# Attention in one-tile periods, with the first slab's loads in the stage before, self loops in the first products and the output bias tile by tile

**Profile.** How to read it: one execution, slowest core, us unless ns; L and a number is a source line. 1 busy time by engine, 2 the same in 40 slices (tenths; PEclk the granted TensorE clock), 3 DMA queues, 4 the chain that set the end, 5 groups by cost and what they waited for, 6 DMA issues and landing times.

```text
span 1573.9 us, 22136 instructions
## 1 busy us (share of the span) xinstructions
PE 1424.1 (90%) x8974; PEld 858.4 (55%) x8974; DVE 939.8 (60%) x1445; ACT 558.5 (35%) x966; POOL 90.4 (6%) x79
## 2 busy tenths in 40 slices
PE   7469999999994687589999999999999999799999
PEld 6458888788883444354444444445444444344444
DVE  7789999899995756335774575454235412342322
ACT  1156665555542323273112311231126222332322
POOL 3010101011000500000000010000110000000000
PEclk9779999999996799889999999999999999799999
DMA  7234333243335433240000010001221022515301
GB/s 275 88 109 137 125 124 119 98 156 123 102 115 191 169 108 128 87 139 27 10 1 1 0 54 0 0 1 51 77 61 54 27 75 67 207 59 192 111 1 54
DMA packets 69967, 138.61 MB, mean 88 GB/s; under 512 B 9698, under 2 KB 22114, under 8 KB 68324
## 3 DMA queue, kind: packets, MB, share of 16 engines
q1 hardware_dynamic: 67220, 125.99, 23.6%
q0 software_dynamic: 1280, 5.77, 1.3%
q10 hardware_dynamic: 1360, 5.38, 0.9%
HBM read 83.80 MB, written 53.31 MB: 87 GB/s over the span
## 4 chain that ended last, share of the span: by engine, by line
PE 51%; DVE 4%; ACT 1%; issue 1%; DMA 0%; SPq 0%; ACTq 0%; DVEq 0%
PE banks L1732 25%; PE banks L1694 13%; PE banks L1802 10%; PE banks L1645 1%; DVE dis L1983 1%; DVE count_max L1984 1%; PE banks L1690 1%; DVE h_gcn_t L1944 0%; ACT h_gcn_t L1568 0%; PE banks L1779 0%; DMA tiles<-x_dram 0%; DVE w_parts L1874 0%; PE banks L1669 0%; ACT h_gcn L1471 0%; DVE tiles L2062 0%
## 5 line engine op out<-in xcount | busy, mean ns | idle before, releaser
L1732 PE MATMUL banks<-g,count 128*128 128x512 f16 x1024 | 229.2, 381 | 0.5 <-DVE tiles L1953 0.5
L1732 PE MATMUL banks<-count,g 128*128 128x512 f16 x1024 | 227.0, 383 | 0.0
L1694 PE MATMUL banks<-w_parts,h_parts 128*128 128x512 f16 x960 | 217.2, 385 | 6.6 <-issue 3.7
L1802 PE MATMUL banks<-g,part 128*128 128x512 f16 x768 | 166.1, 379 | 0.1
L1732 PEld LDWEIGHTS banks<-count,g 128*128 128x128 f16 x1024 | 100.5, 99 | 120.5 <-issue 4.3
L1732 PEld LDWEIGHTS banks<-g,count 128*128 128x128 f16 x1024 | 100.3, 98 | 114.7 <-issue 2.2
L1694 PEld LDWEIGHTS banks<-w_parts,h_parts 128*128 128x128 f16 x960 | 91.8, 99 | 127.0 <-issue 18.9
L659 DVE TENSOR_TENSOR x_sb<-eb_parts,x_sb 128x4096 f16<-128x4096 f16 x64 | 146.1, 2283 | 0.0
L909 PE MATMUL bias_ps<-x_sb 128*128 128x256 f16 x1024 | 125.7, 277 | 8.1 <-DVE bias L669 6.0
L1802 PEld LDWEIGHTS banks<-g,part 128*128 128x128 f16 x768 | 75.1, 98 | 91.0 <-DVE g L1926 0.6
L909 PEld LDWEIGHTS bias_ps<-x_sb 128*128 128x128 f16 x1024 | 100.9, 99 | 30.5 <-DVE x_sb L659 7.3
(11 more groups left out here) (287 smaller groups left out, 1958.7 us busy)
## 6 DMA issues: line engine op xcount, KB each, us to landing
weight_dram<-w_new SPq DMA_DIRECT2D x64, 256.0 KB, 2.4
count<-weight_dram SPq DMA_DIRECT2D x29, 512.0 KB, 7.0
tiles<-x_dram SPq DMA_DIRECT2D x48, 256.0 KB, 3.4
qk_dram<-stage SPq DMA_DIRECT2D x64, 128.0 KB, 1.9
qk<-qk_dram SPq DMA_DIRECT2D x8, 1024.0 KB, 7.1
x_dram<-tiles SPq DMA_DIRECT2D x32, 256.0 KB, 2.8
count<-in_x SPq DMA_DIRECT2D x4, 1024.0 KB, 11.0
h<-in_x SPq DMA_DIRECT2D x16, 256.0 KB, 3.4
```

Source lines behind the costliest of these rows:

```text
L1694: mm = pe.matmul(out, m.h_parts[:, slot, zh, k], m.w_parts[:, zw, k], start=n == 0 and layer != 3, stop=n == len(passes) - 1)
L1732: mm = pe.matmul(m.agg_ps[:, b], lhs, rhs, start=i == 0 and z == 0, stop=i == NT - 1 and z == 1)
L1802: mm = pe.matmul(m.banks[:, b], m.part[:, n % 3, z, b * P:(b + 1) * P], m.g[:, q, gz], start=q == 0 and (z, gz) == (0, 0), stop=q == NT - ...
```

**Old kernel.**

- time, median of 3 runs: 1576.7 us (1572.17 to 1578.6)
- the profiled execution, its time and its span: 1575.56 us, 1573.9 us
- TensorE, VectorE, ScalarE busy in the span: 1424.1, 939.8, 558.5 us
- last four chunk copies (ScalarE) begin: 486.25, 487.70, 489.41, 490.83; the last three wait for stores
- SyncE issues attention's first load: 494.83
- attention's last VectorE operation, layers' first: 660.03, 660.71
- TensorE busy in 505 to 535, 535 to 550, 565 to 580: 17.64 of 30, 11.74 of 15, 11.22 of 15 us
- granted clock in 480 to 505, 505 to 535, 535 to 550: 0.66, 0.60, 1.00
- granted clock in 550 to 565, 625 to 640, 661 to 690: 0.89, 0.82, 0.71
- VectorE, one tile: probabilities, scores, adding out: 548.28 to 550.12, 541.33 to 543.64, 546.73 to 548.36
- GpSimd adds the bias of 16 tiles: 21.88 us from 512.92
- VectorE's multiply and copy of the probabilities, then and later: 1.37 and 1.14; 0.69 and 0.20 us
- in the first products (from 721.28): VectorE ends one result, then splits: 0.75, then 0.68 us from 721.95; ScalarE starts on the next result at 723.15
- TensorE there: 84 matmuls in 18.30 us without a gap, 12 a tile

**Task.**

```python
# attention (8 heads of 64), of h = relu(layernorm(x))
q = (x @ Wq + bq).reshape(num_graphs, n, H, hd)
k = (x @ Wk + bk).reshape(num_graphs, n, H, hd)
v = (x @ Wv + bv).reshape(num_graphs, n, H, hd)
attn = jnp.einsum('bnhd,bmhd->bnmh', q, k) * scale
attn = attn.at[b_idx, loc_src, loc_dst].add(edge_attr @ We + be)
attn = jax.nn.softmax(attn, axis=2)
x = x + jnp.einsum('bnmh,bmhd->bnhd', attn, v).reshape(n_total, hid) @ Wo + bo
...
# the first graph layers, of h = relu(layernorm(x)); three in a row
row = jnp.concatenate([edge_index[0], loops])
col = jnp.concatenate([edge_index[1], loops])
h = h @ W
out = jax.ops.segment_sum(h[row] * norm[:, None], col, num_segments=n) + b
...
# two more layers: one with loops and norm, one with edge weights
```

**Modification.** The first slab's q and k are loaded within the build, into the place of the k weights, and its v into the place of the input tiles; The last four chunks are copied by ScalarE and VectorE in turn, the last two of them into the stage buffers. In attention each engine walks through periods of one tile: in period t TensorE turns tile t+1, makes the output product of tile t, mixes tile t+1 and makes the scores of tile t+4; the other engines follow with the same offsets. The x tiles are loaded slab by slab, and GpSimd adds the output bias to a tile when that tile's probabilities are made. The self loops are added by VectorE in the first layer's products, one tile behind each result, and the sums wait for them.

```diff
+def chunk_place(m, c):
+
+    if c < LAST - 2:
+        return m.w_new[:, c % 2]
+    return m.stage[:, c % 2 * 2:c % 2 * 2 + 2].rearrange("p b n -> p (b n)")
+def chunk_mark(c, first_round):
+    if first_round and c >= LAST - 4:
+        late = c - (LAST - 4)
+        if late % 2 == 1:
+            return "new_late", late // 2 + 1
+        return "new", LAST - 4 + late // 2 + 1
+    return "new", c + 1
...
-    m.wk = sb("wk_sb", [P, KT, D], F32)
-    m.h = sb("h0", [P, 2, D], F32)
     m.h_t = sb("h0_t", [P, KT, SCOLS], F32)
-    m.h_slab = m.h_t, m.h[:].rearrange("p b d -> p (b d)").rearrange("p (k n) -> p k n", k=KT)
+    m.h_slab = keep.h[:].rearrange("p b d -> p (b d)").rearrange("p (k n) -> p k n", k=KT), m.h_t[:]
...
+    def copy_late(c):
+
+        bank, _ = uses["chunk", c]
+        dve.wait_ge(s["chunk"], c + 1)
+        if c < LAST - 2:
+            dve.wait_ge(s[f"store{c % 2}"], 16 * (c // 2))
+        else:
+            for i in range(STAGES):
+                dve.wait_ge(s[f"out_p{i}"], 16 * (4 * NT + 2 * NT) // STAGES)
+        dve.tensor_scalar(chunk_place(m, c), m.work_ps[:, bank], keep.scale[:, 3:4], None, ALU.mult).then_inc(s["new_late"], 1)
...
-        for c in range(LAST - 4, LAST):
+    for c in range(LAST - 4, LAST):
+        if not first_round:
             add_weights(c)
+        elif c % 2 == 1:
+            copy_late(c)
...
-        if c >= 2:
+        if 2 <= c < LAST - 2:
             act.wait_ge(s[f"store{c % 2}"], 16 * (c // 2))
-        act.activation(m.w_new[:, c % 2], m.work_ps[:, bank], ACT.Copy, scale=keep.scale[:, 3:4]).then_inc(s["new"], 1)
+        if c >= LAST - 2:
+            for i in range(STAGES):
+                act.wait_ge(s[f"out_p{i}"], 16 * (4 * NT + 2 * NT) // STAGES)
+        act.activation(chunk_place(m, c), m.work_ps[:, bank], ACT.Copy, scale=keep.scale[:, 3:4]).then_inc(s["new"], 1)
...
-        for c in range(LAST - 4, LAST):
+        for c in range(LAST - 4, LAST, 2):
             copy_weights(c)
...
                     load_h(0)
                     load_h(1)
+                    for i in range(STAGES):
+                        sp.wait_ge(s[f"out_p{i}"], 16 * (2 * KT // STAGES))
+                    sp.dma_start(keep.qk_first, io["qk_dram"][0]).then_inc(keep.attention_sems["in_qk0"], 16)
...
+                if piece[0] == "v" and piece[2] == NT - 3 and piece[3] == 1:
+                    for i in range(STAGES):
+                        sp.wait_ge(s[f"out_p{i}"], 16 * ((2 * KT * SLABS + 4) // STAGES))
+                    sp.dma_start(keep.h[:], io["v_dram"][0:2 * P, :].rearrange("(j p) d -> p j d", p=P)).then_inc(keep.attention_sems["in_v0"], 16)
...
-    m.qk = sb("qk", [P, 2, 2, KT, SCOLS], F32)
-    m.v = sb("v", [P, 2, 2, D], F32)
-    m.prob = sb("prob", [P, 2, 2, D + GN], F32)
+    m.qk = keep.qk_first, sb("qk", [P, 2, KT, SCOLS], F32)[:]
+    m.v = keep.h[:], sb("v", [P, 2, D], F32)[:]
+    m.prob = sb("prob", [P, 4, D + GN], F32)
...
-def attention_order():
-
...
+FIRST = -4
+
+def attention_periods():
+    return range(FIRST, NT + 1)
+
+def is_tile(t):
+    return 0 <= t < NT
...
     def load_qk(slab):
-        sp.dma_start(m.qk[:, slab % 2], io["qk_dram"][slab]).then_inc(s[f"in_qk{slab % 2}"], 16)
+        sp.dma_start(m.qk[slab % 2], io["qk_dram"][slab]).then_inc(s[f"in_qk{slab % 2}"], 16)
 
     def load_v(slab):
-        sp.dma_start(m.v[:, slab % 2], v_view[:, 2 * slab:2 * slab + 2]).then_inc(s[f"in_v{slab % 2}"], 16)
-    for slab in range(2):
-        load_qk(slab)
-        load_v(slab)
+        sp.dma_start(m.v[slab % 2], v_view[:, 2 * slab:2 * slab + 2]).then_inc(s[f"in_v{slab % 2}"], 16)
+
+    def load_x(slab):
+        sp.dma_start(keep.x[:, 2 * slab:2 * slab + 2, :], x_view[:, 2 * slab:2 * slab + 2, :]).then_inc(s[f"in_x{slab}"], 16)
+    load_qk(1)
+    load_x(0)
     sp.dma_start(m.bo_row[:], io["L0_gnn_bo"].unsqueeze(0).to_broadcast([P, D])).then_inc(s["in_bo"], 16)
-    for slab in range(SLABS):
-        sp.dma_start(keep.x[:, 2 * slab:2 * slab + 2, :], x_view[:, 2 * slab:2 * slab + 2, :]).then_inc(s[f"in_x{slab}"], 16)
-    for slab in range(SLABS):
-        if slab + 2 < SLABS:
+    load_v(1)
+    load_x(1)
+    for t in attention_periods():
+        slab, odd = divmod(t + 4, 2)
+        if odd and slab + 2 < SLABS:
             sp.wait_ge(s["score"], 2 * slab + 2)
             load_qk(slab + 2)
-        for t in (2 * slab, 2 * slab + 1):
-            sp.wait_ge(s["wo_done"], t + 1)
-            sp.dma_start(io["x_dram"][t * P:(t + 1) * P, :], keep.x[:, t, :]).then_inc(s["out_x"], 16)
-        if slab + 2 < SLABS:
-            sp.wait_ge(s["weighed"], 4 * slab + 4)
+            load_x(slab + 2)
+        if is_tile(t - 1):
+            sp.wait_ge(s["wo_done"], t)
+            sp.dma_start(io["x_dram"][(t - 1) * P:t * P, :], keep.x[:, t - 1, :]).then_inc(s["out_x"], 16)
+        slab, odd = divmod(t + 1, 2)
+        if is_tile(t + 1) and odd and slab + 2 < SLABS:
+            sp.wait_ge(s["weighed"], t + 2)
             load_v(slab + 2)
     sp.wait_ge(s["out_x"], 16 * NT)
 
...
     pool.wait_ge(s["in_bo"], 16)
     for t in range(NT):
         pool.wait_ge(s[f"in_x{t // 2}"], 16)
+        pool.wait_ge(s["prob"], t + 1)
         pool.tensor_tensor(keep.x[:, t, :], keep.x[:, t, :], m.bo_row[:], ALU.add).then_inc(s["plus"], 1)
...
-def attention_act(nc, io, keep, m, s, order):
+def attention_act(nc, io, keep, m, s):
     act = nc.scalar
     act.dma_start(m.wo[:], weight_view(io["L0_gnn_Wo"])).then_inc(s["in_wo"], 16)
 
...
+    def exponentials(t):
+        prob = m.prob[:, t % 4, 0:D]
+        act.wait_ge(s["lowered"], t + 1)
+        act.activation(prob, prob, ACT.Exp).then_inc(s["exped"], 1)
+
+    def copy_turned(t, i):
+        act.wait_ge(s["turned"], 2 * t + i + 1)
+        if t:
+            act.wait_ge(s["weighed"], t)
+        act.copy(m.prob_t[:, i], m.pt_ps[:, i]).then_inc(s["copied_prob"], 1)
+
+    def copy_mixed(t):
+        act.wait_ge(s["weighed"], t + 1)
+        if t:
+            act.wait_ge(s["wo"], t)
+        for k in range(KT):
+            op = act.activation(m.att_t[:, k].rearrange("p (g n) -> p g n", g=2), m.av_ps[:, :, k * GN:(k + 1) * GN],
+                                ACT.Identity, bias=keep.bv_col[:, k:k + 1])
+        op.then_inc(s["copied_av"], 1)
+    for t in attention_periods():
+        if is_tile(t + 1):
+            copy_turned(t + 1, 0)
+            copy_turned(t + 1, 1)
+        if is_tile(t + 3):
+            exponentials(t + 3)
+        if is_tile(t + 1):
+            copy_mixed(t + 1)
     act.wait_ge(s["var"], 1)
     act.sqrt(keep.rstd[:], keep.rstd[:]).then_inc(s["std"], 1)
...
-def attention_pe(nc, io, keep, m, s, order):
+def attention_pe(nc, io, keep, m, s):
     pe = nc.tensor
 
...
+    def turn(t):
+        pe.wait_ge(s["prob"], t + 1)
+        for i in range(2):
             if t:
                 pe.wait_ge(s["copied_prob"], 2 * t - 1 + i)
             for b in range(KT):
                 c = b * P + i * GN
-                mm = pe.transpose(m.pt_ps[:, i, b * P:(b + 1) * P], m.prob[:, z, j, c:c + P], keep.ident[:])
+                mm = pe.transpose(m.pt_ps[:, i, b * P:(b + 1) * P], m.prob[:, t % 4, c:c + P], keep.ident[:])
+            mm.then_inc(s["turned"], 1)
+
+    def mix(t):
...
+        mm.then_inc(s["weighed"], 1)
+
+    def output(t):
+        pe.wait_ge(s["copied_av"], t + 1)
+        if t >= 2:
+            pe.wait_ge(s["wo_done"], t - 1)
+        if t == 0:
+            pe.wait_ge(s["in_wo"], 16)
+        for k in range(KT):
+            mm = pe.matmul(m.wo_ps[:, t % 2], m.att_t[:, k, :], m.wo[:, k, :], start=k == 0, stop=k == KT - 1)
+        mm.then_inc(s["wo"], 1)
+    for t in attention_periods():
+        if is_tile(t + 1):
+            turn(t + 1)
+        if is_tile(t):
+            output(t)
+        if is_tile(t + 1):
+            mix(t + 1)
+        if is_tile(t + 4):
+            scores(t + 4)
...
+def attention_dve(nc, io, keep, m, s):
     dve = nc.vector
     bias = keep.bias[:].rearrange("p (h t) m -> p h t m", h=H)
     n_dve = 0
-    for t in range(NT):
-        first = 2 * t % GPC
-        diag = keep.count[:, t, t // PER].rearrange("p v g -> p g v")[:, first:first + 2]
-        dve.tensor_tensor(diag, diag, keep.ident[:].rearrange("p (g v) -> p g v", g=2), ALU.add)
-
...
-    for piece in order:
-        if piece[0] == "scores":
-            scores(*piece[1:])
-        if piece[0] == "prob":
-            probabilities(*piece[1:])
-        if piece[0] == "mix" and piece[3] == 3:
-            op = add_out(*piece[1:3])
+    for t in attention_periods():
+        if t < -1 and is_tile(t + 3):
+            scores(t + 3)
+        if is_tile(t + 2):
+            probabilities(t + 2)
+        if t >= -1 and is_tile(t + 3):
+            scores(t + 3)
+        if is_tile(t - 1):
+            op = add_out(t - 1)
...
+                        if layer == 0:
+                            pe.wait_ge(s["looped"], i + 1)
...
+    def add_loop(t):
+
```

(123 more changed lines are left out.)

1 line of the change is left out of this document (removed).

**Effect.** Change in run time: -2.6%.

The changed kernel takes 1533.26 us (median of 4 runs, 1531.25 to 1535.47) against 1574.43 for the kernel before in the same comparison: 41.2 us less, a ratio of 0.9737 with a 95% interval of 0.9707 to 0.9767. The profiled execution has a span of 1534.2 us against 1573.9.

What follows compares the result with a forecast made beforehand. Attention was taken as a chain with no engine full, TensorE becoming the bound in one-tile periods; 32 - 4 + 16 - 3 = 41 us less gives 1536 us, 8 times in 10 between 1524 and 1550.

Steps and rivals of the forecast that it cites:

- the steady part: Attention, first to last output product: one-tile periods remove 32 us, less some 4 for the low clock.
- the start: Start of attention to the first output product, with last chunks copied without waits for stores: 16 us less.
- TensorE needs about 6.5 us a tile: Attention's tiles: TensorE becomes the bound at some 6.5 us instead of 8.67, removing 32 us over 15 tiles.
- some 4 us of that are lost: Attention's tiles: denser work still begins at the low clock, taking some 4 us off the 32.
- the first output product comes 16 us earlier: Start of attention: without the load wait and self loops, and with faster chunk copies, it starts at 508, not 523.82.
- the last chunks are copied without waits for stores: Last chunks before attention: copying them without waits for stores gives about 3 us, within the start's 16.
- the self loops cost 3 us in the first products: First products: loops of 0.58 us a tile between VectorE's splits make every second split late, about 3 us given back.
- output bias tile by tile: Attention: bias goes from a 21.88 us block, with VectorE's operations up to twice as long, to single tiles without slowing.

**Why the prediction was right, and which steps of it were wrong.**

The forecast was 1536 us and 41 us less; measured were 1533.26 us and 41.2 less. The main cause is as forecast, and shown: attention ran as a chain, in which TensorE waited behind each part of a tile for ScalarE's copy. In one-tile periods the copies of one tile lie under the products of another, and the waits ahead of the 16 output products went from 19.9 us in all to 1.7. With this order alone, on the kernel before, the time was 1536.87 us, 38.9 less; with everything else of the change but the old order it was 1572.68, 3.1 less. That the total came out so close is luck, though: the steady part gave 38.8 us where 28 were forecast, the start, with the end of the build, 4.4 where 16 were, and the two errors nearly cancel.

- Forecast: TensorE needs about 6.5 us a tile and becomes the bound instead of 8.67. Right in kind, a little high in size. The period is 6.12 us, TensorE busy in 30.00 of 30 us. The sum of TensorE's rows counted the end of each operation that the next one overlaps. 15 tiles take 91.29 us instead of 130.06, 6.09 each.
- Forecast: some 4 us of that are lost because the denser work begins at the low clock. This failed. The low clock cost the changed kernel some 0.3 us in its first output product, and the kernel before 7.4 us in four of them. The first output product took 4.00 us where it had taken 6.18: the granted clock was still 0.50 at 522 to 524 and then rose, to 0.83 in 524 to 526 and 1.00 from 526 on, where it stayed. In the kernel before it rose only near the end of that product and then fell to 0.50 three more times (in 560 to 562, 628 to 630 and 638 to 640, 0.52 in the last), so that three more output products took 5.28 to 5.40 us instead of 3.70. From the first to the last output product the mean was 0.94 and is 1.00. So some 7 of the 38.8 us (an estimate, from the lengths of these four products) are clock that the denser work got back, and 26.9 are idle time that is gone. The periods bring both: with them alone the clock was 1.00 and the first output product took 3.70 us, with everything else but them 0.94 and 6.74 us.
- Forecast: the first output product comes 16 us earlier, since the first scores need not wait for a load and VectorE has no self loops to add. This failed, and is the largest error. Counted from attention's first load it came 2.8 us earlier, and the end of the build was 1.6 us shorter. Without the load to wait for, the first scores began 2.7 us sooner after that load's issue, but only the first 16 matmuls: then TensorE stood 6.82 us because its next instructions came late, behind the loads issued at the same moment. VectorE could read the first scores only 0.5 us sooner than before (12.13 us after the first load, 12.62 before). With the loads held back until the first scores the gap was 2.16 us. With the self loops put back at the start, VectorE added them in 9.27 us, mostly under the gap, and the first output product came 23.07 us after the first scores against 23.15: taking them away won nothing there. The kernel before had the same gap, 2.46 us long, and it lay under the loops; it was in the trace and was not counted. The Trainium skill (Runtime: NRT & Kernel Launch, section Instruction fetch mechanics) says that an engine fetches its instructions by DMA, that a taken branch to a target outside the blocks at hand forces a fetch before the engine goes on, and that the cost of crossing into the next block is mostly hidden. The instruction packet moved some 2.4 us ahead of the first scores agrees, since the kernel has a branch (`nc.If(rounds > 1)`) just before this stage; hidden the next one is not here, with 6.82 us.
- Forecast: the last chunks are copied without waits for stores, about 3 us. The time from the last turns of chunks to the end of their copies fell from 6.0 us (485.52 to 491.52) to 3.6 (489.97 to 493.57), but it then took 4.1 us instead of 3.3 until attention's first load. 1.6 us remain.
- Forecast: the self loops cost 3 us in the first products, where every second split comes too late. The mechanism is what the trace shows, but not in all tiles. A late split costs 0.3 us (results 2.59 and 2.90 us apart in turn), and only three come late, in the last seven tiles: the block of 84 matmuls there grew from 18.30 to 19.22 us. In the tiles ahead TensorE also turns tiles, the splits are in time with the loops between them, and two tiles take 6.17 to 6.19 us as before. The way from the layers' first load to the first sums grew by 1.36 us; 0.92 of it is this block, and most of the rest lies ahead of TensorE's first turn, 7.50 us after that load instead of 6.95.
- Forecast: output bias tile by tile, beside operations of VectorE that it does not slow. Mostly right: VectorE's subtraction took 0.69 us, and 1.41 with all tiles at once; the multiply of the second tile's probabilities, beside one such addition, still took 1.14. The forecast had VectorE's operations up to twice as long beside GpSimd; that was too low for the copy of 64 columns, 1.14 us instead of 0.20 with all tiles at once. With the periods and the bias added at once 15 tiles took 92.82 us, 1.5 more. From VectorE's first read of scores to the first output product it was 16.37 us before, 15.63 with the periods and the bias at once, and 14.05 in the changed kernel. This is most of the 2.8 us that the start won; the additions were not moved alone, so how much of it is theirs is not shown.
- Not forecast: from the first sums to the end the changed kernel took 840.8 us instead of 843.2, with the same work. TensorE waits once for 2.6 us in the first sums in all six kernels. In the three profiles with the self loops in the first products the granted clock stays at 1.00 after it; in the three with the loops at the start of attention it falls to 0.83 over 10 us. A later stretch of 20 us has 0.74 against 0.66. The stretch to the end is 840.8, 840.8 and 841.3 us in the three, and 843.2, 843.2 and 843.9 in the others. So the loops in the products cost about 0.9 us there, and went with 2.4 us less behind them. Each kernel has one profile, the whole times do not tell 1 or 2 us apart, and why the clock falls in one and not in the other was not tried: this stays open.

The profiled spans differ by 39.7 us: 38.8 + 2.8 + 1.6 - 1.4 + 2.4 = 44.2, less 4.45 by which the profiled execution of the changed kernel came later to the build, with the same instructions up to there.

**What to carry to other kernels.**

When a stage alternates between a matrix product and a copy of its result, add up what each engine needs for one tile; if every sum is well under the tile's time, stagger the tiles so that the copies of one lie under the products of another, and expect the largest sum, here 6.12 us instead of 8.67. Count the clock with it: here the waits within each tile went with a granted clock of 0.94, the dense periods with 1.00. A load or a job taken from the start of a stage is worth only what nothing else covers: look in the trace for a gap marked "issue" just after a branch or barrier, and see what the loads issued at that moment do to it before counting the gain.

**What the hardware showed that was not expected.**

- A packet of instructions waits among data. TensorE's gap after its first 16 matmuls was 2.46 and 2.39 us in the two kernels whose first scores come only after a load has landed, 6.82, 6.05 and 6.08 in three that start their scores at once beside the loads, and 2.16 in the one with the loads held back. In all six a 16 KB packet of instructions is moved 2.2 to 2.8 us before TensorE goes on, and the packet ahead of it 3.0 us before that without loads, 6.0 to 8.0 with them: in the first two kernels it was late as well, under the wait for the load.
- A chain in which no wait of TensorE was longer than 1.25 us went with a lower clock. With TensorE busy in 101.50 of 130.06 us the granted clock was 0.94 and fell to about 0.50 three times in between; in the one-tile periods, with 89.61 of 91.29, it was 1.00.
- The granted clock after one and the same 2.6 us wait was 1.00 in three kernels and 0.83 over 10 us in three others, one profile each. The kernels of each kind share where the self loops are added, about 1 us of work ahead, and the stretches behind differ by 2.4 us. That the one brings the other is not shown.
- Beside GpSimd's additions VectorE's operations on two operands in its own memory took 0.85 to 1.42 us instead of 0.69, and a copy of 64 columns 1.14 instead of 0.20, while its reductions and the one addition from a product bank that fell beside them (530.04, kernel before) kept their 0.69.
